# All four score products of a tile issued together, the fourth into the bank of the tile's output

### What is the reference?

```python
h = layernorm(x) * (1 + ca) + sa
x = x + ga * retention(h)
h = layernorm(x) * (1 + cb) + sb
x = x + gb * experts(h)

# retention, per head
qk = einsum('bhmd,bhnd->bhmn', qr, kr) * mask          # mask: causal, with decay
qk = qk / clip(abs(qk.sum(-1)), 1.0)
out = einsum('bhmn,bhnd->bhmd', qk, v)
out = (out - out.mean(-1)) / sqrt(out.var(-1) + 1e-05)
out = silu(g) * out @ o_w + o_b

# experts, per row
mult, sel = sparse_mixer_top2(h @ gate_w.T)
y = sum over the two selected of mult * (silu(h @ w1) * (h @ w3)) @ w2
```

### What does the change do?

`scores` now takes all four products of a tile in one call. The first three go to the banks of the turn, the fourth to `out_bank`, and the call first waits until that bank is free: for the logits to be read at tile 0, for `copy_out` of the tile before at the others. `values` no longer waits for `outT_ready` but for the fourth product to be read. The ranks of the router take a place in the turn of three banks. The calls of `scores` and `values` move among the steps of the expert pipeline, `scores` of tile t now always behind `values` of tile t-1 and one expert step. On ScalarE `copy_out` of tile 2 goes ahead of `copy_gated` of tile 0; on VectorE the masking of the fourth product moves ahead of `head_variance` at tile 1 and ahead of `add_state` at tile 2.

```diff
@@ -76,11 +76,10 @@
 
 USES = """
         raw3 hT gatedT2 q qrot k krot oproj2 gatedT3 oproj3 kT mod vg0 vg1 vg2 vg3 score00
-        score01 score02 score03 score10 score11 score12 raw0 score13 state0 score20 score21
-        score22 state1 score23 raw1 score30 score31 score32 score33 gatedT0 state2 raw2
-        oproj0 gatedT1 oproj1
+        score01 score02 score10 score11 score12 raw0 rank state0 score20 score21 score22
+        state1 raw1 score30 score31 score32 gatedT0 state2 raw2 oproj0 gatedT1 oproj1
         """.split()
-LATE = [f"raw{T - 1}"] + [f"{name}{t}" for t in (T - 2, T - 1) for name in ("gatedT", "oproj")]
+LATE = [f"raw{T - 1}", "rank"] + [f"{name}{t}" for t in (T - 2, T - 1) for name in ("gatedT", "oproj")]
 USE = {name: k for k, name in enumerate(USES)}
 assert len(USES) % TURNS == 0
@@ -404,33 +404,37 @@
                     last = pe.transpose(ps[:, t * P:(t + 1) * P], kT[:, t * P:(t + 1) * P], ident)
                 filled(last, i, "kT")
 
-            def scores(i, t, groups):
+            def scores(i, t, b):
 
                 pe.wait_ge(qk_ready, (i + 1) * 2)
                 pe.wait_ge(heads_ready, i + 1)
-                for g in groups:
-                    ps = take(i, f"score{t}{g}")
+                if b is not None and t == 0:
+                    pe.wait_ge(logits_read, b + 1)
+                elif t == 0:
+                    pe.wait_ge(modT_step, 1)
+                else:
+                    pe.wait_ge(outT_ready, i * T + t)
+                for g in range(NG):
+                    ps = take(i, f"score{t}{g}") if g < TURNS else out_bank
                     rows = slice(g * HP, (g + 1) * HP)
-                    filled(pe.matmul(ps[:].rearrange("p (h m) -> p h m", h=HG), kT[rows, t * P:(t + 1) * P],
-                                     q_heads[rows, :, t * P:(t + 1) * P], start=True, stop=True), i, f"score{t}{g}")
-
-            def values(i, t, b):
-
-                pe.wait_ge(reader(f"score{t}{NG - 1}"), read_at(i, f"score{t}{NG - 1}"))
+                    product = pe.matmul(ps[:].rearrange("p (h m) -> p h m", h=HG), kT[rows, t * P:(t + 1) * P],
+                                        q_heads[rows, :, t * P:(t + 1) * P], start=True, stop=True)
+                    if g < TURNS:
+                        filled(product, i, f"score{t}{g}")
+                    else:
+                        product.then_inc(fourth_full, 1)
+
+            def values(i, t):
+
+                pe.wait_ge(reader(f"score{t}{TURNS - 1}"), read_at(i, f"score{t}{TURNS - 1}"))
+                pe.wait_ge(fourth_read, i * T + t + 1)
                 if t == 1:
                     pe.wait_ge(reader("state0"), read_at(i, "state0"))
                 elif t > 1:
                     pe.wait_ge(state_ready, i * (T - 2) + t - 1)
 
-                if b is not None and t == 0:
-                    pe.wait_ge(logits_read, b + 1)
-                if b is not None and t == 1:
-                    pe.wait_ge(ranks_read, b + 1)
                 if t == 0:
                     pe.wait_ge(reader(f"vg{T - 1}"), read_at(i, f"vg{T - 1}"))
-
-                if t or not_first(i):
-                    pe.wait_ge(outT_ready, i * T + t)
                 for g in range(NG):
                     ps = out_bank[:, g * P:(g + 1) * P]
                     if t:
@@ -488,16 +492,15 @@
                                      start=True, stop=True)
                 last.then_inc(logits_full, 1)
 
-            def rank(b, i):
+            def rank(b):
 
                 if not not_first(b):
                     pe.wait_ge(masks_loaded, 16)
                 pe.wait_ge(picked_ready, b + 1)
-                if i is not None:
-                    pe.wait_ge(outT_ready, i * T + 1)
+                ps = take(b, "rank")
                 for n, ones in enumerate(("below", "ones")):
-                    last = pe.matmul(out_bank[:, n * E:(n + 1) * E], table(ones), picked[:], start=True, stop=True)
-                last.then_inc(ranks_full, 1)
+                    last = pe.matmul(ps[:, n * E:(n + 1) * E], table(ones), picked[:], start=True, stop=True)
+                filled(last, b, "rank")
 
             def tile_step(f, s):
 
@@ -600,39 +603,34 @@
                 values_and_gates(i, 3)
                 if b is not None:
                     logits(b)
-                scores(i, 0, range(TURNS))
+                scores(i, 0, b)
                 if f is not None:
                     tile_step(f, 7)
-                scores(i, 0, range(TURNS, NG))
-                if f is not None:
                     tile_step(f, 8)
-                values(i, 0, b)
-                scores(i, 1, range(TURNS))
+                values(i, 0)
                 if f is not None:
                     tile_step(f, 9)
+                scores(i, 1, b)
                 transpose_out(i, 0)
                 if b is not None:
-                    rank(b, i)
-                scores(i, 1, range(TURNS, NG))
+                    rank(b)
                 state_update(i, 0)
                 if f is not None:
                     tile_step(f, 10)
-                scores(i, 2, range(TURNS))
-                values(i, 1, b)
+                values(i, 1)
                 if f is not None:
                     tile_step(f, 11)
+                scores(i, 2, b)
                 state_update(i, 1)
                 if f is not None:
                     tile_step(f, 12)
-                scores(i, 2, range(TURNS, NG))
                 transpose_out(i, 1)
                 if f is not None:
                     tile_step(f, 13)
-                values(i, 2, b)
-                scores(i, 3, range(TURNS))
+                values(i, 2)
                 if f is not None:
                     tile_step(f, 14)
-                scores(i, 3, range(TURNS, NG))
+                scores(i, 3, b)
                 transpose_gated(i, 0)
                 state_update(i, 2)
                 if f is not None:
@@ -643,7 +641,7 @@
                 if f is not None:
                     tile_step(f, 16)
                 out_project(i, 1)
-                values(i, 3, b)
+                values(i, 3)
                 if f is not None:
                     tile_step(f, 17)
 
@@ -666,7 +664,7 @@
                 logits(b)
                 for s in range(LOGITS_AT, RANK_AT):
                     tile_step(f, s)
-                rank(b, None)
+                rank(b)
                 for s in range(RANK_AT, NT + 3):
                     tile_step(f, s)
 
@@ -710,7 +708,7 @@
             def part_heads(i):
 
                 if not_first(i):
-                    act.wait_ge(turn_full, filled_at(i - 1, f"score{T - 1}{NG - 1}"))
+                    act.wait_ge(fourth_full, i * T)
                 else:
                     act.wait_ge(rotary_loaded[1], 16)
                 act.wait_ge(qk_ready, i * 2 + 1)
@@ -872,8 +870,8 @@
                 copy_raw(i, 1)
                 if f is not None:
                     tile_step(f, 14)
+                copy_out(i, 2)
                 copy_gated(i, 0)
-                copy_out(i, 2)
                 if f is not None:
                     tile_step(f, 15)
                 copy_raw(i, 2)
@@ -1032,11 +1030,17 @@
                 if t or not_first(i):
                     dve.wait_ge(out_full, i * T + t)
                 for g in groups:
-                    dve.wait_ge(turn_full, filled_at(i, f"score{t}{g}"))
-                    dve.tensor_tensor(probs[:, g * HG:(g + 1) * HG, :],
-                                      bank(f"score{t}{g}")[:].rearrange("p (h m) -> p h m", h=HG),
-                                      causal.unsqueeze(1).to_broadcast([P, HG, P]), ALU.mult)\
-                       .then_inc(read, count(i, f"score{t}{g}", "dve"))
+                    if g < TURNS:
+                        dve.wait_ge(turn_full, filled_at(i, f"score{t}{g}"))
+                    else:
+                        dve.wait_ge(fourth_full, i * T + t + 1)
+                    ps = bank(f"score{t}{g}") if g < TURNS else out_bank
+                    masked = dve.tensor_tensor(probs[:, g * HG:(g + 1) * HG, :], ps[:].rearrange("p (h m) -> p h m", h=HG),
+                                               causal.unsqueeze(1).to_broadcast([P, HG, P]), ALU.mult)
+                    if g < TURNS:
+                        masked.then_inc(read, count(i, f"score{t}{g}", "dve"))
+                    else:
+                        masked.then_inc(fourth_read, 1)
 
             def head_variance(i, t):
 
@@ -1148,13 +1152,14 @@
                 end()
 
             def take_ranks(b):
-                dve.wait_ge(ranks_full, b + 1)
-                dve.tensor_copy(counts[:], out_bank[:, 0:2 * E].rearrange("p (n e) -> p n e", n=2)).then_inc(ranks_read, 1)
+                dve.wait_ge(turn_full, filled_at(b, "rank"))
+                dve.tensor_copy(counts[:], bank("rank")[:, 0:2 * E].rearrange("p (n e) -> p n e", n=2))\
+                   .then_inc(read, count(b, "rank", "dve"))
 
             def route(b, f):
```

(16 more changed lines are left out.)

### Where does the old version spend its time?

One profiled execution on the slowest core, in us unless ns is written; L12 is line 12 of the kernel. 1 busy time (PEld: TensorE's weight loads), 2 busy tenths in 40 slices (PEclk: granted clock), 3 DMA queues, 4 the chain that ended last, 5 costly groups with the idle time before them and its releaser, 6 DMA issues. The chain is left out here.

```text
span 636.0 us, 12184 instructions
## 1 busy us (share of the span) xinstructions
PE 557.3 (88%) x3300; PEld 323.8 (51%) x3300; DVE 342.9 (54%) x1158; ACT 306.8 (48%) x794; POOL 347.4 (55%) x326
## 2 busy tenths in 40 slices
PE   4689888989999999999998999899999999785980
PEld 3234443455556555554565555555564556453550
DVE  1643447445575658555864496448754764361222
ACT  2210350036745674457454744575367644744660
POOL 2321462646076766757575758465767575554424
PEclk9665796569999999999998999899999999978895
DMA  8700000110102112210221113102130113022322
GB/s 245 216 18 0 1 17 2 56 42 1 39 28 76 49 35 63 78 50 25 67 84 42 33 54 93 46 23 64 33 104 22 51 35 93 22 63 78 89 75 58
DMA packets 47652, 36.07 MB, mean 57 GB/s; under 512 B 3312, under 2 KB 44400, under 8 KB 47344
## 3 DMA queue, kind: packets, MB, share of 16 engines
q1 hardware_dynamic: 43504, 27.06, 15.3%
q0 software_dynamic: 4096, 8.43, 4.5%
HBM read 20.30 MB, written 15.18 MB: 56 GB/s over the span
## 5 line engine op out<-in xcount | busy, mean ns | idle before, releaser
L1430 POOL TENSOR_TENSOR head_rstd<-head_var,minus_half 128x16 f32<-128x16 f32 x32 | 93.3, 2914 | 144.9 <-DVE head_var L1051 142.6
L529 PE MATMUL bank<-w_sb,xT 128*128 x240 | 129.1, 621 | 0.0
L1036 DVE TENSOR_TENSOR probs<-bank,tab 128x512 f32<-128x512 f32 x128 | 82.5, 686 | 62.1 <-PE bank L414 42.9
L1210 DVE TENSOR_TENSOR act_sb<-silu_h,bank 128x256 f32<-128x256 f32 x120 | 50.2, 418 | 108.7 <-ACT silu_h L808 101.4
L801 ACT ACTIVATE xT<-bank,mod_ffn 128x128 f32<-128x128 f32 x120 | 54.9, 458 | 110.1 <-PE bank L518 110.1
L414 PE MATMUL bank<-q_heads,kT 32*128 32x512 f32 x256 | 89.4, 732 | 3.3 <-DVE probs L1036 3.1
L1466 POOL DMA_INDIRECT y_back<-results,dest_back x64 | 61.5, 962 | 41.1 <-issue 28.7
L1446 POOL DMA_INDIRECT rows<-n_rows,dest x64 | 62.4, 975 | 30.5 <-issue 17.1
L554 PE MATMUL bank<-w_sb,actT 128*128 x480 | 77.3, 284 | 1.3 <-ACT y_rows L821 1.3
L808 ACT ACTIVATE silu_h<-bank 128x256 f32<-128x256 f32 x120 | 46.1, 384 | 47.3 <-PE bank L529 47.3
L554 PEld LDWEIGHTS bank<-w_sb,actT 128*128 128x128 f32 x480 | 64.2, 194 | 4.3 <-issue 3.4
(11 more groups left out here) (155 smaller groups left out, 850.3 us busy)
## 6 DMA issues: line engine op xcount, KB each, us to landing
tile_rows<-rows SPq DMA_DIRECT2D x24, 322.5 KB, 3.8
results<-y_rows SPq DMA_DIRECT2D x24, 320.0 KB, 3.6
x_sb<-in_x SPq DMA_DIRECT2D x8, 256.0 KB, 2.9
w_sb<-in_w SPq DMA_DIRECT2D x1, 2048.0 KB, 19.3
out<-out_sb SPq DMA_DIRECT2D x7, 256.0 KB, 3.0
w_sb<-in_w SPq DMA_DIRECT2D x1, 1024.0 KB, 14.5
rows<-n_rows,dest POOLq DMA_INDIRECT x64, 2.3
y_back<-results,dest_back POOLq DMA_INDIRECT x64, 2.5
```

The lines of the kernel that those rows point to most:

```text
L529: pe.matmul(h_bank[k % 2][:], xT[:, k % 2, :], w13_sb[:, bass.ds(tile_experts[k % 4], 1), :].rearrange("p o c -> p (o c)"), start=True, st ...
L1036: dve.tensor_tensor(probs[:, g * HG:(g + 1) * HG, :], bank(f"score{t}{g}")[:].rearrange("p (h m) -> p h m", h=HG), causal.unsqueeze(1).to_ ...
L1210: dve.tensor_tensor(act_sb[:, k % 2, :], silu_h[:, k % 2, :], h_bank[k % 2][:, I:2 * I], ALU.mult).then_inc(act_ready, 1)
L1430: pool.tensor_tensor(head_rstd[:], head_var[:, t % 2], minus_half[:], ALU.pow).then_inc(pool_norm_step, 1)
```

### What were the times without the change?

| | |
|---|---|
| median of 3 runs | 633.57 us (632.5 to 634.86) |
| the profiled execution's own time | 637.82 us |
| its span | 636.0 us |
| mean granted TensorE clock | 0.903 |
| TensorE matmul busy | 557.3 us, 88% of the span |
| VectorE busy | 342.9 us, 54% |
| ScalarE busy | 306.8 us, 48% |
| GpSimd busy | 347.4 us, 55% |
| score products (L414), busy, mean of one | 89.4 us, 732 ns, x256 |
| their masking (L1036), busy, mean of one | 82.5 us, 686 ns, x128 |

### What happened to the run time?

New time over old: 1.028, so slower.

The change made the kernel slower: 653.30 us (652.12 to 653.60, 4 runs) against 634.22 us, a ratio of 1.028 with a 95% interval of 1.020 to 1.035. The profiled execution spans 651.7 us against 636.0 us; that is 15.7 us and not the 19.1 us between the medians, as the profiled execution of the kernel before took 637.82 us, more than its median.

What follows compares the result with a forecast made beforehand. The prediction took TensorE to bound the loop: 5.4 us of added waits against 4.4 us removed lose 1.0 us a batch, 8 us over eight, and the first two may add 1 or 2, giving 643 us, range 629 to 653.

Steps and rivals of the forecast that it cites:

- the two bank waits: TensorE waits for the output bank, about 1.0 us at tiles 2 and 3, and the first score's, about 0.7 at 1-3.
- A lone product of 32 rows costs 1.1 us and one issued with three others almost nothing: Score products on TensorE: issuing the fourth with the other three removes about 1.1 us a tile, 4.4 us a batch.
- The scores of tiles 2 and 3 wait about 1.0 us for the output bank: Scores directly behind an expert step wait until ScalarE has copied the output bank, about 1.0 us at each tile.
- The next product waits 0.7 us for the first score's bank at tiles 1, 2 and 3, and 0.4 us more at tile 3: Behind the scores TensorE waits for VectorE's masking, about 0.7 us a tile; tile 3's second bank adds some 0.4.
- The sum: 5.4 us of added waits against 4.4 us removed, 1.0 us a batch: Per batch, waits of 2.0 + 2.1 + 0.4 + 0.5 + 0.4 us against 4.4 us saved: 1.0 us lost.
- tile 0 (0.4 predicted): At tile 0 the logits must be read and VectorE's masking is late: about 0.4 us added.
- tile 1 (1.2): First score's bank, about 0.7 us; VectorE busy until 304.39 us, ranks and state wait for two banks, about 0.5.
- tile 2 (1.7): At tile 2 about 1.0 us for the output bank and about 0.7 us for the first score's bank.
- tile 3 (2.1): At tile 3 about 1.0 us for the output bank, 0.7 for the first score's bank, 0.4 for the second.
- The first two batches lose 1.0 us each, as the others, and 1 or 2 us more: 1.0 us lost in every batch; the first two, without expert steps to hide a wait, may add 1 or 2 us.
- The way to the other side: the waits overlap and cost 3.2 us a batch, 624 us: Bank waits overlap each other and VectorE's backlog, costing 3.2 us a batch: near 624 us; faster by over 0.5%, chance 0.22.

### Why was the prediction half right?

The forecast was 643 us, 1.5% slower; 653.3 us were measured, 3.0% slower than the 634.2 us of before and on the upper edge of the stated range of 629 to 653 us. The direction and the two bank waits were right, and the loss was about twice the one forecast.

The main cause of the outcome is two waits of TensorE, on both sides of the four score products, at tiles 2 and 3. Ahead of them it waits 1.11 and 1.13 us for ScalarE to empty the output bank, and with ScalarE's two copies moved ahead of an expert step, and nothing else, the kernel took 639.1 us, 14 us less. Behind them it waits 0.62 and 0.69 us for VectorE to read the first scores. With an expert step put there as well, and VectorE's share of that step moved ahead of the masking, it took 627.0 us, 12 us less again and 1.1% faster than the kernel before. So these waits turned the gain into a loss.

**A lone product of 32 rows costs 1.1 us and one issued with three others almost nothing.** Right: four together show 1.14 us, three 1.13 us, one 1.12 us, and the scores' busy time fell by 44.1 us. The Trainium skill, in "TensorE: Matmul & The Clock Gate", Part 3 on packing small matmuls, says that such products on distinct groups of 32 rows run at the same time. This trace agrees. That page of the Trainium skill gives 3.07 times the speed for four; here the next product starts 1.07 us after the four and 1.05 us after a lone one, so four cost about as much as one, and for this kernel the trace decides. With the fourth product issued by itself again, in the kernel with the early copies, a pass at full clock took 2.7 us more, so part of the 4.2 us of four lone products is hidden behind other waits.

**The scores of tiles 2 and 3 wait about 1.0 us for the output bank.** Right: 1.11 and 1.13 us. Moving the copies took 0.98 us out of each of the two stretches.

**The next product waits 0.7 us for the first score's bank at tiles 1, 2 and 3, and 0.4 us more at tile 3.** Nearly right: 0.77, 0.62, and 0.53 + 0.16 us in the idle times; the second part at tile 3 is smaller there than was said.

**The sum: 5.4 us of added waits against 4.4 us removed, 1.0 us a batch.** This is the step that failed. In a pass at full clock the changed kernel loses 2.8 us. Four lone products at 1.05 us are 4.2 us saved, so 7.0 us were added. To share them out, TensorE's timeline was cut at the start of each tile's output products, and each stretch was credited with 1.05 us for every issue of score products that it no longer holds. By this it was 0.7 us at tile 0 (0.4 predicted), 1.8 at tile 1 (1.2), 2.1 at tile 2 (1.7) and 2.45 at tile 3 (2.1). Every term was too small, for one reason at least: the idle time in a row is less than the wait costs. At tile 2 the rows say 1.11 + 0.62 = 1.73 us, while from start to start of the products the same two waits cost 1.16 + 0.83 = 1.99 us, since successive products overlap by a tenth or two of a microsecond when nothing stops them. Tile 1 was off the most: the prediction took VectorE for busy with the router's picks there, so that later scores would cost it nothing, as before, when it went from the picks straight to the masking. In the changed kernel it was done with the picks at 307.74 us and idled 1.30 us until the scores came, since TensorE now has an expert step ahead of them.

**Nothing was said of the clock.** Left out, and it mattered: behind the new gaps TensorE ran at half its clock for about 3 us at a time, in three of the six batches with expert steps, and that adds 5.5 us to the profiled execution, which is 15.7 us longer than that of before. The Trainium skill, in "TensorE: Matmul & The Clock Gate", Part 1 on the clock gate, says that the two levels are 1.2 and 2.4 GHz and that recent activity decides between them; this trace agrees with the levels, by a product of 1.91 us in place of 1.02 us. With ScalarE's copies early the trace shows no half clock between the tiles' outputs. That the gaps bring it is not shown all the same: with an expert step directly behind the scores two gaps of about 1.1 us stood at each of the two tiles in every pass and there was no half clock between the outputs, and with the fourth product issued by itself it came behind single gaps of 0.77 to 0.93 us, in five of six passes. What brings it stays open.

**The first two batches lose 1.0 us each, as the others, and 1 or 2 us more.** Wrong in sign: they end 5.0 us earlier, and 3.8 us of that lie behind the start of the first batch's `kT` transposes, where the change can act. The mean granted clock is 0.68 from 20 to 150 us, a lone score product takes 2.04 to 2.07 us there, and waits of 0.9 us stand behind score products in the kernel before as well. That joining the products saves more there than the waits add is an estimate from these rows; no run tests it. The gain stands against 22.3 us that the six other batches lost between the start of their logits and the start of their last tile's output.

**The way to the other side: the waits overlap and cost 3.2 us a batch, 624 us.** They did not overlap by themselves, and with TensorE's expert step alone moved directly behind the scores the kernel took 656.7 us. With three changes of order, on ScalarE, TensorE and VectorE, the waits around the scores of tiles 2 and 3 went (at tile 3 one of 0.24 us for an input of the expert step is left), and the kernel took 627.0 us.

### What carries over to other kernels?

Products on different groups of 32 rows can be worth issuing together, as here, but one burst needs all its banks at once: look who must have emptied a bank before the burst, and who wants one of its banks right behind it. When one engine's order is changed, move the other engines' orders with it: here TensorE's expert step came ahead of the scores while VectorE kept its own behind their masking, and an expert step put there to cover a wait only waited itself, until VectorE's order followed. Count a wait from start to start of the instructions around it, not by the idle time of a row.

### What did the runs show that was not expected?

The mean clock that one kernel is granted differs from one execution to the next. With ScalarE's copies moved early, five of ten executions took 635.8 to 637.3 us at a clock of 0.904 or 0.905, and five 640.9 to 641.9 us at 0.897 or 0.898. That fits stretches at half clock which come in some executions and not in others, though only one of the ten has a trace; a difference of 1% between single executions says little here.

At the tiles where the clock fell in the loop of the changed kernel, no single gap was longer than 1.13 us; there were two or three of them within 3 us. The same gaps at the same tiles brought half clock in some passes (388 to 396 us) and not in others (318 to 324 us, all at full clock), and with the expert step directly behind the scores gaps of 1.11 and 1.10 us, at tile 2 of one pass for instance, brought none between the outputs in any pass.
